# Two head groups in one bank of value products, and a layer normalisation that changes its engine, in a fused attention and mixture-of-experts kernel

## The diff under test

Head groups 0 and 1, and groups 2 and 3, now accumulate in the same bank O: each head's weights are 25 columns wide instead of 9, with V and the ones in the first 9 columns for even groups and in columns 16 to 24 for odd ones, and zeros elsewhere. One save, one turn by transposes and one division then serve two groups, at slots 12 and 22, 14 and 24, and 14 to 16 and 24 to 26. V is written by four VectorE operations instead of one. The third normalisation is taken from VectorE (slot 33), which now only computes the shift, minus mean times reciprocal deviation; ScalarE applies scale and shift with four activations at slot 34.

```diff
@@ -36,6 +36,7 @@
 NB, SEQ, D = 16, 512, 128
 TILES = SEQ // P
 NH, DH = 16, 8
+BESIDE = 16
 FFC = 4
 NE, TOPK, GROUPS, TOPG = 32, 4, 8, 4
 GE = NE // GROUPS
@@ -55,9 +56,9 @@
 
 
 
-PE_AT = {"t1": -17, "sf": -15, "t2": -10, "q": -9, "k": -7, "v": 1, "pv": (5, 6, 7, 7), "by_token": 9, "ct": 28, "wo": 29, "t3": 35, "ff1": (36, 37, 38, 39), "ff2": (41, 42, 43, 44), "t4": 52, "logits": 54, "counts": 66}
-ACT_AT = {"n1T": -17, "n2T": -10, "q_out": -9, "k_out": -7, "q_part2": -8, "k_part2": -6, "save": 7, "ctT": 28, "n3T": 35, "h1": (36, 37, 38, 39), "x2T": 52, "exp": 60}
-DVE_AT = {"stats0": -22, "aggr0": -21, "norm0": -18, "x1": -15, "stats1": -14, "aggr1": -13, "norm1": -11, "q_rest": -9, "k_rest": -7, "v_out": 1, "den": 9, "rden": 10, "ctx": 11, "xm": 29, "stats2": 30, "aggr2": 31, "norm2": 33, "xf": 44, "stats3": 45, "aggr3": 46, "norm3": 49, "lg": 54, "group_max": 55, "group_top": 56, "group_four": 57, "group_mark": 58, "group_left": 59, "masked": 60, "top": 61, "top_four": 62, "top_mark": 63, "sel": 64, "weight_sum": 65, "row": 66, "pos": 66, "carry": 67, "slots8": 67, "idx": 68}
+PE_AT = {"t1": -17, "sf": -15, "t2": -10, "q": -9, "k": -7, "v": 1, "pv": (5, 6, 7, 7), "by_token": 14, "ct": 28, "wo": 29, "t3": 35, "ff1": (36, 37, 38, 39), "ff2": (41, 42, 43, 44), "t4": 52, "logits": 54, "counts": 66}
+ACT_AT = {"n1T": -17, "n2T": -10, "q_out": -9, "k_out": -7, "q_part2": -8, "k_part2": -6, "save": 12, "ctT": 28, "norm2": 34, "n3T": 35, "h1": (36, 37, 38, 39), "x2T": 52, "exp": 60}
+DVE_AT = {"stats0": -22, "aggr0": -21, "norm0": -18, "x1": -15, "stats1": -14, "aggr1": -13, "norm1": -11, "q_rest": -9, "k_rest": -7, "v_out": 1, "den": 14, "rden": 15, "ctx": 16, "xm": 29, "stats2": 30, "aggr2": 31, "shift2": 33, "xf": 44, "stats3": 45, "aggr3": 46, "norm3": 49, "lg": 54, "group_max": 55, "group_top": 56, "group_four": 57, "group_mark": 58, "group_left": 59, "masked": 60, "top": 61, "top_four": 62, "top_mark": 63, "sel": 64, "weight_sum": 65, "row": 66, "pos": 66, "carry": 67, "slots8": 67, "idx": 68}
 POOL_AT = {"rstd0": -21, "xsf": -20, "rstd1": -12, "x1b": -8, "xfb": -8, "q_less2": -7, "k_less2": -5, "rstd2": 31, "xs": 31, "rstd3": 47, "row": 68, "scatter": (69, 70, 73, 74, 75, 75, 77, 77, 78, 78, 80, 81, 82, 83, 84, 85)}
 PE_LATE = {"counts": {NB - 3: 62, NB - 2: 60}}
 ACT_LATE = {"exp": {NB - 2: 57}}
@@ -199,9 +200,10 @@
         QF, KF = sb("QF", [P, SEQ]), sb("KF", [P, SEQ])
         QP = [sb(f"QP{i}", [P, SEQ], BF16) for i in range(3)]
         KP = [sb(f"KP{i}", [P, SEQ], BF16) for i in range(3)]
-        VONE = pair("VONE", [P, TILES, NH, DH + 1])
+        VONE = pair("VONE", [P, TILES, NH, BESIDE + DH + 1])
         OSB = sb("OSB", [P, SEQ])
-        DEN, RDEN = sb("DEN", [P, TILES, 4]), sb("RDEN", [P, TILES, 4])
+        SHIFT2 = sb("SHIFT2", [P, TILES])
+        DEN, RDEN = sb("DEN", [P, TILES, 8]), sb("RDEN", [P, TILES, 8])
         CTX, CTXT = sb("CTX", [P, TILES, D]), sb("CTXT", [P, SEQ])
         H1 = sb("H1", [P, FFC, SEQ])
 
@@ -223,6 +225,7 @@
         tok_next = sem("tok_next")
 
         setup_pool, setup_dve, setup_act = sem("setup_pool"), sem("setup_dve"), sem("setup_act")
+        v_zeroed, shift2_ready = sem("v_zeroed"), sem("shift2_ready")
         stacks_zeroed, sfw_ready, qk_weights = sem("stacks_zeroed"), sem("sfw_ready"), sem("qk_weights")
 
         dve_slots = sem("dve_slots")
@@ -589,7 +592,11 @@
                 if (n, s) == (-1, 13):
                     nc.vector.memset(O[:, :], 0.0).then_inc(setup_dve, 1)
                     for i in range(2):
-                        nc.vector.memset(VONE[i][:, :, :, DH:DH + 1], 1.0).then_inc(setup_dve, 1)
+                        nc.vector.memset(VONE[i][:, :, :, :], 0.0).then_inc(v_zeroed, 1)
+                        dve.wait_ge(v_zeroed, i + 1)
+                        heads = VONE[i][:, :, :, :].rearrange("p t (g a i) w -> p (t g) a i w", a=2, i=4)
+                        nc.vector.memset(heads[:, :, 0, :, DH], 1.0)
+                        nc.vector.memset(heads[:, :, 1, :, BESIDE + DH], 1.0).then_inc(setup_dve, 1)
                     nc.vector.memset(ALLONE[:, :], 1.0).then_inc(setup_dve, 1)
                     nc.vector.memset(SEL[:, :, :], 0.0).then_inc(setup_dve, 1)
                     nc.vector.memset(FILL[:, :, :], 0.0).then_inc(stacks_zeroed, 1)
@@ -637,20 +644,22 @@
                         op0=ALU.max, op1=ALU.mult)
                 last.then_inc(relu_dve, 1)
 
-            def context(b, hg, step):
-
-                lc = LC[:, :].rearrange("p (t h r) -> p t h r", t=TILES, h=4)
+            def context(b, pair, step):
+
+                lc = LC[:, :].rearrange("p (t h r) -> p t h r", t=TILES, r=BESIDE)
                 if step == 0:
-                    dve.wait_ge(ot_done, 4 * b.n + hg + 1)
+                    dve.wait_ge(ot_done, 2 * b.n + pair + 1)
                     return nc.vector.tensor_scalar(DEN[:, :, :], lc[:, :, :, DH], SUM_EPS, None, ALU.add)
                 if step == 1:
                     return nc.vector.reciprocal(RDEN[:, :, :], DEN[:, :, :])
-                dst = CTX[:, :, 4 * DH * hg:4 * DH * (hg + 1)].rearrange("p t (h c) -> p t h c", h=4)
-                if hg == 0:
+                if pair == 0:
                     after(dve, ct_done, b.n)
-                nc.vector.tensor_tensor(dst, lc[:, :, :, 0:DH],
-                                        RDEN[:, :, :].unsqueeze(3).to_broadcast([P, TILES, 4, DH]),
-                                        ALU.mult).then_inc(ctx_ready, 1)
+                for a in range(2):
+                    at = 4 * DH * (2 * pair + a)
+                    last = nc.vector.tensor_tensor(
+                        CTX[:, :, at:at + 4 * DH].rearrange("p t (h c) -> p t h c", h=4), lc[:, :, a::2, 0:DH],
+                        RDEN[:, :, a::2].unsqueeze(3).to_broadcast([P, TILES, 4, DH]), ALU.mult)
+                last.then_inc(ctx_ready, 1)
                 return None
 
             def select(e):
@@ -740,9 +749,12 @@
                         dve.wait_ge(t1_done, c.n + 1)
                         normalise(1, NORM[1], X1, c).then_inc(n2_ready, 1)
                         owed, last = owed or last is not None, None
-                    if d := due(b, s, DVE_AT["norm2"]):
-                        after(dve, t3_done, d.n)
-                        normalise(2, NORM[2], XM, d).then_inc(n3_ready, 1)
+                    if d := due(b, s, DVE_AT["shift2"]):
+                        dve.wait_ge(rstd_ready[2], d.n + 1)
+                        after(dve, n3_ready, d.n)
+                        nc.vector.scalar_tensor_tensor(out=SHIFT2[:, :], in0=MV[2][:, :, 0], scalar=-1.0,
+                                                       in1=RSTD[2][:, :], op0=ALU.mult, op1=ALU.mult
+                                                       ).then_inc(shift2_ready, 1)
                         owed, last = owed or last is not None, None
                     if c := due(b, s, DVE_AT["q_rest"]):
                         dve.wait_ge(q01_ready, c.n + 1)
@@ -761,15 +773,20 @@
                             dve.wait_ge(setup_dve, 5)
                         dve.wait_ge(v_done, c.n + 1)
                         after(dve, pv_done, 4 * (c.n - 1))
-                        nc.vector.tensor_tensor(
-                            VONE[c.par][:, :, :, 0:DH], LA[:, :].rearrange("p (t h c) -> p t h c", t=TILES, h=NH),
-                            BV[:, :].rearrange("p (h c) -> p h c", h=NH).unsqueeze(1).to_broadcast(
-                                [P, TILES, NH, DH]), ALU.add).then_inc(v_ready, 1)
+                        for hg in range(4):
+                            own = slice(BESIDE * (hg % 2), BESIDE * (hg % 2) + DH)
+                            mine = slice(4 * DH * hg, 4 * DH * (hg + 1))
+                            added = nc.vector.tensor_tensor(
+                                VONE[c.par][:, :, 4 * hg:4 * hg + 4, own],
+                                tiles(LA)[:, :, mine].rearrange("p t (h c) -> p t h c", h=4),
+                                BV[:, mine].rearrange("p (h c) -> p h c", h=4).unsqueeze(1).to_broadcast(
+                                    [P, TILES, 4, DH]), ALU.add)
+                        added.then_inc(v_ready, 1)
                         owed, last = owed or last is not None, None
                     for step, name in enumerate(("den", "rden", "ctx")):
-                        for hg in range(4):
-                            if q := due(b, s, DVE_AT[name] + 5 * hg):
-                                owed, last = owed or last is not None, context(q, hg, step)
+                        for pair in range(2):
+                            if q := due(b, s, DVE_AT[name] + 10 * pair):
+                                owed, last = owed or last is not None, context(q, pair, step)
                     if d := due(b, s, DVE_AT["xm"]):
                         dve.wait_ge(wo_done, d.n + 1)
                         dve.wait_ge(x_used, d.n + 1)
@@ -983,9 +1000,9 @@
```

(46 more changed lines are left out.)

## What the kernel has to compute

```python
def _attention(x, wq, bq, wk, bk, wv, bv, wo, bo):
    ...
    scores = jnp.einsum('bhqd,bhkd->bhqk', q, k) / jnp.sqrt(jnp.float32(D))
    causal = jnp.tril(jnp.ones((s, s), jnp.float32))
    att = jax.nn.relu(scores) * causal
    att = att / (jnp.sum(att, axis=-1, keepdims=True) + 1e-09)
    ctx = jnp.einsum('bhqk,bhkd->bhqd', att, v)
    ctx = ctx.transpose(0, 2, 1, 3).reshape(b, s, H)
    return ctx @ wo.T + bo
...
out = _layernorm(x, g2, b2)
out = _attention(out, wq, bq, wk, bk, wv, bv, wo, bo)
x = x + out
out = _layernorm(x, g3, b3)                 # the third normalisation
out = jax.nn.relu(out @ ff1_w.T + ff1_b)
out = out @ ff2_w.T + ff2_b
return x + out
```

## The kernel as it stood

| | |
|---|---|
| median of 3 runs | 1223.87 us (1220.71 to 1227.97) |
| the profiled execution: time, span | 1229.04 us, 1226.5 us |
| mean granted TensorE clock | 0.944 |
| busy over the span: TensorE matmul, VectorE, ScalarE, GpSimd | 83%, 62%, 41%, 64% |
| from 300 to 350 us: TensorE, VectorE, ScalarE, GpSimd busy in 50 us | 43.94, 40.79, 26.77, 32.24 us |
| granted clock there | 1.00 |
| mean weight load of 128 columns, 4-byte (L1270) | 192 ns |

### Its profile

How to read it: one execution, slowest core, us unless ns; L and a number is a source line. 1 busy time by engine, 2 the same in 40 slices (tenths; PEclk the granted TensorE clock), 3 DMA queues, 4 the chain that set the end, 5 groups by cost and what they waited for, 6 DMA issues and landing times.

```text
span 1226.5 us, 23488 instructions
## 1 busy us (share of the span) xinstructions
PE 1012.0 (83%) x7800; PEld 583.9 (48%) x7800; DVE 754.3 (62%) x2719; ACT 502.9 (41%) x820; POOL 786.9 (64%) x888
## 2 busy tenths in 40 slices
PE   2568889798889988998899851999988978888696
PEld 1223444344445444443454431677656656665342
DVE  5546777777887788777877732455534434343466
ACT  1345555535555555555455410333322322223007
POOL 3213327647766776677566667777777777777756
PEclk9989999989999999999999965899998988899798
DMA  2677768934543444354344223774644654452595
GB/s 76 156 185 187 200 170 216 208 94 138 145 117 116 144 140 115 117 150 140 91 129 145 76 66 106 231 218 155 202 138 143 184 166 137 136 165 76 201 367 202
DMA packets 220004, 188.43 MB, mean 154 GB/s; under 512 B 19952, under 2 KB 194160, under 8 KB 219888
## 3 DMA queue, kind: packets, MB, share of 16 engines
q1 hardware_dynamic: 120560, 101.11, 28.5%
q10 hardware_dynamic: 76800, 43.59, 13.8%
q0 software_dynamic: 22528, 42.24, 10.5%
HBM read 63.59 MB, written 98.11 MB: 132 GB/s over the span
## 4 chain that ended last, share of the span: by engine, by line
PE 31%; POOL 21%; issue 16%; DVE 15%; ACT 8%; DMA 5%; SPq 2%; ACTq 1%; DVEq 0%; POOLq 0%
POOL y L546 16%; PE O L1193 7%; DVE ATT L633 3%; PE SC L1161 3%; PE LB L1270 3%; DVE NORM_C L616 2%; POOL slots L478 2%; PE SC L1321 2%; DVE STATS L605 2%; DMA y<-OUTB,IDS 2%; DMA KS<-KP 2%; ACT ATT L980 2%; PE LA L1134 2%; ACT ATT L983 2%; SPq L362 2%
## 5 line engine op out<-in xcount | busy, mean ns | idle before, releaser
L546 POOL DMA_INDIRECT y<-OUTB,IDS x320 | 306.5, 958 | 99.2 <-issue 93.6
L478 POOL DMA_INDIRECT slots<-ROWS,IDX x256 | 250.9, 980 | 76.6 <-issue 76.3
L1193 PE MATMUL O<-ATT,VONE 128*9 128x512 f32 (+3 forms) x2048 | 178.6, 444 | 13.6 <-ACT ATT L983 12.5
L633 DVE SCALAR_TENSOR_TENSOR ATT<-SC,CAUSAL 128x512 f32<-128x512 f32 x256 | 163.5, 679 | 31.7 <-PE SC L1161 31.7
L980 ACT ACTIVATE ATT<-SC 128x1024 f32<-128x1024 f32 x128 | 131.3, 1026 | 91.1 <-PE SC L1161 88.3
L1161 PE MATMUL SC<-QS,KS 64*128 64x128 bf16 (+1 forms) x2048 | 128.7, 236 | 39.1 <-DMA KS<-KP 19.6
L1086 ACT ACTIVATE SH<-SC 128x256 f32<-128x256 f32 (+1 forms) x128 | 62.8, 490 | 206.9 <-PE LA L1322 123.4
L458 POOL TENSOR_TENSOR VE<-MV,EPS 128x4 f32<-128x4 f32 x64 | 13.1, 204 | 209.3 <-DVE MV L610 209.0
L1161 PEld LDWEIGHTS SC<-QS,KS 64*128 64x128 bf16 x2048 | 59.0, 95 | 163.9 <-issue 77.9
L1330 PEld LDWEIGHTS LC<-W,HT 128*128 128x128 f32 x384 | 58.0, 211 | 69.6 <-DVE HT L911 45.6
L911 DVE TENSOR_TENSOR HT<-SH,LB 128x512 f32<-128x512 f32 x64 | 35.3, 552 | 88.6 <-PE LC L1330 63.0
(11 more groups left out here) (220 smaller groups left out, 1883.5 us busy)
## 6 DMA issues: line engine op xcount, KB each, us to landing
LIST<-slots SPq DMA_DIRECT2D x32, 810.0 KB
slots<-FILL ACTq DMA_DIRECT2D x64, 324.0 KB, 4.9
y<-FILL ACTq DMA_DIRECT2D x32, 512.0 KB
QS<-QP SPq DMA_DIRECT2D x96, 128.0 KB
KS<-KP SPq DMA_DIRECT2D x96, 128.0 KB
YA<-y SPq DMA_DIRECT2D x8, 1024.0 KB, 10.8
W<-in_w_dram SPq DMA_DIRECT2D x96, 64.0 KB
slots<-FILL ACTq DMA_DIRECT2D x32, 162.0 KB
```

Source lines behind the costliest of these rows:

```text
L478: pool.indirect_dma_start(out=slots[:, :], out_offset=bass.IndirectOffsetOnAxis(ap=IDX[f.par][:, tile, k:k + 1], axis=0), in_=ROWS[f.par][ ...
L546: pool.indirect_dma_start(out=y4[:, :], out_offset=bass.IndirectOffsetOnAxis(ap=IDS[q][:, tile:tile + 1], axis=0), in_=OUTB[q][:, tile, :] ...
L633: last = nc.vector.scalar_tensor_tensor(out=att_diagonal(hg, side, h), in0=SC[:, 2 * (s % 2) + side, :].rearrange("p (k q) -> p k q", k=TI ...
L1193: last = nc.tensor.matmul(O[32 * i:32 * i + DH + 1, key * P:SEQ], VONE[b.par][:, key, 4 * hg + i, :], att, start=key == 0, stop=key == 2)
```

## A guess before measuring

The chain of waits between ScalarE, TensorE and VectorE bounds a 41.2 us sequence, TensorE about nine tenths busy. Removed 1.5 us less added 0.5 and 0.1 gives 0.9 us, times 15 about 13 us: 1211 us, range 1194 to 1227.

## On the chip

Faster: a run takes 0.5% less time than it did.

| | before | changed |
|---|---|---|
| median of 18 runs each | 1225.24 us (1220.34 to 1227.97) | 1219.10 us (1215.78 to 1220.63) |
| ratio, 95% interval | | 0.995 (0.994 to 0.9959) |
| span of the profiled execution | 1226.5 us | 1217.3 us |
| first list of the experts copied (end of the attention stage) | 770.48 us | 759.93 us |

What follows compares the result with a forecast made beforehand.

Steps and rivals of the forecast that it cites:

- times 15: Last step of the sum: 0.9 us saved per sequence, times 15, is about 13 us.
- a turn of a head group at slot 9: TensorE's removed turn of a group by transposes at slot 9, taken as on the chain: 0.64 us saved per sequence.
- Half of the turn of slot 19: Other removed turn, TensorE work just ahead of the value projection whose end starts VONE: half of its 0.64 us counted.
- The save of slot 17: Removed save of the value bank at slot 17, said to lie on the chain: 0.58 us saved per sequence.
- The V write in four operations: V write as four operations instead of one of 0.69 us, on the chain: about 0.5 us more per sequence.
- The wider weights: Product's weights grow from 9 to 25 columns: 14 ns more per load, mostly hidden, 0.1 us added per sequence.
- The moved normalisation: Third normalisation moved to ScalarE: four activations of 0.33 us, 1.3 us, tiles at about 445.3; the transposes gain nothing.

## Looking back

### Why the forecast was right in direction and too large

**What was forecast.** A saving of 0.9 us in each of 15 sequences, 13 us in all, and 1211 us (1194 to 1227). Measured over 18 runs each: 1219.1 against 1225.24 us, 6.1 us, less than half of the forecast. Direction and range held, the size did not. Two steps failed. The last one, "times 15", took the saving of one sequence for a saving of the whole launch and put the TensorE clock and the end of the attention stage at nothing. And the largest term of the sum, 0.64 us for a turn of a head group at slot 9, stood for work that was not on the chain of waits; that the sum per sequence (0.9 us) still came near the measured 0.78 us was luck.

In what follows, the period is the time from one sequence's cast of Q's remainder on ScalarE (slot 12) to the next sequence's, and an undisturbed period is one without a fall of the TensorE clock: 41.20 us before, 40.42 us after the change.

**The main cause of the gain was misread.** The gain comes from the bank LC being free when TensorE needs it for the transposes of the routed rows at slot 12. The forecast counted 0.64 us for a removed turn of a head group at slot 9, because the chain of waits had "PE LC L1134 x4", 0.64 us, at 479.88 us. That line belongs to a helper for all transposes, and the bank LC has other users. The timeline shows the input: LC<-IDENT,ROWS, the transposes of the routed rows, which the change leaves in place. What the change removed was the 0.75 us of idle TensorE ahead of them: they had waited until VectorE's division of slot 11 had read the turned head group out of LC. Counted from the cast, the products ahead of these transposes start at 38.51 us before and 38.53 us after, the transposes at 40.02 and 39.31 us. With one turn and its division put back at slots 9 to 11 as spare work in the changed kernel, TensorE again waited 0.78 us there, and the undisturbed period rose from 40.42 to 41.29 us, above the 41.20 us of the kernel before. Turns alone put back at slots 9 and 19, with nobody reading them, cost 0.34 us, and the chain then ran through the one of slot 19 only. So the reader of the bank, with the wait for it, rather than TensorE's 0.6 us of transposes, is the largest single cause. VectorE's three small operations came back with the reader, and their own share was not measured.

**Half of the turn of slot 19, 0.32 us: borne out.** The 0.34 us just named is its measure. That it is a half was a choice, with no row behind it.

**The save of slot 17, 0.58 us: right in kind, a little large.** Two copies put back on ScalarE cost 0.45 us. The amounts of the three experiments, 0.87, 0.45 and 0.34 us, must not be added: they make 1.66 us, and the period changed by 0.78 us. In the changed kernel's own chain the missing save shows as 0.38 us where the feed-forward block's ReLU follows (10.67 us after the cast; the save stood at 11.05), and nothing of it is left at slot 6 (30.38 against 30.26 us). That each wait, put back by itself, leads again, while other work follows close behind when all are gone, is a reading of these numbers and was not tested by itself.

**The V write in four operations, 0.5 us: too large.** It took 0.88 us instead of 0.69, so 0.19 us more. Before, a division of 0.20 us followed it on the chain, which is gone; the two together took 0.89 us before, and the V write takes 0.88 us now. The division at slot 6 grew in turn from 0.19 us (one group) to 0.39 us (two), so that the chain has as much division as before. The forecast had none of this.

**The wider weights, 0.1 us: nothing seen against it.** A load rose from 89 to 103 ns, by the 14 ns estimated. Loads run beside the products, and their share of the period was not measured by itself.

**The moved normalisation, worth nothing: not so in the undisturbed period, where its worth depends on the sharing.** One activation with scale and shift from memory took 0.41 us and not 0.33, and TensorE's transposes waited 1.02 us for ScalarE; they start 5.65 us after the cast, before 5.51 us. In the kernel before, the move alone lengthened the period from 41.20 to 41.37 us. But once the bank LC is free early, the work on VectorE is the next limit: with the sharing alone the period was 40.75 us, because the normalisation there lasts 3.90 us, until GpSimd's three additions are over. The move takes 0.33 us from that. In the time of the launch no worth of it is shown: the sharing alone ran at 0.9964 of the kernel before (0.994 to 0.9987), the whole change at 0.995 (0.994 to 0.9959) and, on another chip, at 0.9968 (0.9952 to 0.9983). The Trainium skill ("ScalarE: Activation LUTs", section "What ACT_TABLE_LOAD costs") gives an activation 186 ns and 0.833 ns a column, 93 ns more for each of scale and bias that comes from memory, and 93 ns of overlap between neighbours. By that rule the estimate is 479 ns for one and 1.64 us for four; the rows have 484 ns and 1.65 us. The exponentials of 32 columns, from which the forecast scaled, have one such operand, the bias.

**Times 15: the step that made the forecast too large.** The undisturbed period fell by 0.78 us, near the 0.9 of the forecast; 15 times that would be 11.7 us. But the changed kernel's TensorE fell to its 1.2 GHz level more often. Between 290 and 640 us two traces of it have six and seven falls, two of the kernel before one and two, and five other variants none or one each. In its eighteen runs the median of the mean clock was 0.938, and 0.934 against 0.9475 where both ran on one chip. In the steady part a period with a fall took 41.12 to 41.23 us instead of 40.42. Over the last eight periods the traces give 40.90 and 40.98 us a period, where the kernel before has 41.42 and 41.61: 0.57 us gained on average and not 0.78. The variant with two copies put back, whose undisturbed period is 0.45 us longer, had no fall there and kept 40.87 us; the sharing alone, with one fall, had 40.86 us, and the variant with two turns put back, with none, 40.76 us. So the falls took back all that the faster period had over these.

Stage by stage, as the mean of two traces each: the first seven periods gave 4.8 us, the last eight 4.6 us, the end of the attention stage took back 0.9 us, and a later first cast and the experts 0.2 us each; the spans are 8.1 us apart. The first seven are the least certain, as each kernel's own two traces differ there by 2 to 4 us (288.7 and 286.7 us before, 280.9 and 285.0 after). The end of the stage, from the last sequence's cast to the first list of the experts, took 124.0 and 123.7 us in the changed kernel and 122.9 in both traces before. TensorE spent 54 to 55 us at half clock there in all four, so the clock is not the reason. In one trace each, the sharing alone took 123.3 us there and the move of the normalisation alone 125.4 us, which points at the move; it was not tested further.

The timed runs show less than the traces: 6.1 us, and 4.9 us on the other chip. The traced executions were not typical. The first one of the kernel before took 1229.04 us, 3.8 us above the median of 1225.24 and above each of the 18 timed runs (at most 1227.97), and the second one of the changed kernel 1220.08 us, 3.8 us under the median of 1223.84 on its chip. So the traces overstate the gain, and in which stage the remaining 2 us lie stays open.

**What stays open: why the clock falls.** More work on TensorE alone doesn't do it: the variant with two turns put back had TensorE busy for 315.3 of 350 us and no fall, the changed kernel 315.5 and 316.5 with six and seven. Nor do waits: in the sequence that ended at 513.18 us, TensorE was busy for 19.7 of 20 us, then idle for 0.68 and 1.11 us within 3 us, and the clock fell at about 504 us:

```profile
502.10 0.66 PE L1158 MATMUL LB<-IDENT,CTX 128*128 128x128 f32 x4 [0.68 <-DVE CTX L659]
503.87 0.40 PE L1185 MATMUL SC<-QS,KS 64*128 64x128 bf16 x8 [1.11 <-DVE ATT L640]
504.21 2.04 PE L1164 MATMUL LB<-WO,CTXT 128*128 128x128 f32 x8
```

The variants without a fall were idle there as much: in the emptiest 5 us at this place TensorE was busy for 3.20 us with the turns put back and 3.21 us with the copies, against 3.20 us here (499 to 504 us). At half clock the eight products took 2.04 us; afterwards the period repeats, and the fall comes in five or six periods of eight, at the same place. Only that it belongs to this kernel's timing, and comes back on another chip, is shown.

### What to carry to other kernels

When a chain of waits names a helper's line and a shared bank, look up the input in the timeline before you count the step as removed. Here a PSUM bank with several users was held by a late reader, and its 0.75 us of idle TensorE mattered more than the 0.6 us of transposes that were cut. Multiply a saving per iteration only by what the clock and the ends of the stage leave of it, and expect the savings of parts neither to add nor to stay the same when another part changes.

### What the runs showed of the hardware

A VectorE operation on four columns, the shift, took 1.07 us (mean 1071 ns in ten), while a like one on four columns (L673 before) took 157 ns. It ran from 473.17 us beside GpSimd's addition XS (472.96 to 474.22 us) and ended with it. So did the 3.90 us of normalisation with three additions; four operations of the same shape on NORM_C took 1.11 us without them. The Trainium skill ("SBUF — State Buffer", section "SBUF: two separate sides") calls the port pair that VectorE and GpSimd share "an exclusive lock, not a bandwidth split"; the traces agree with it in both places. Moving the normalisation to ScalarE took these 3.9 us off VectorE, but left 1.07 us for four columns.
